# Six PSUM banks shared by two chains, a replanned opening with six weight slots, and one store wait moved to the end of SyncE's program

## The chip, the cores and the metric

The kernel runs on 1 core of one Trainium2 chip. The metric is device time in microseconds, the median of three runs: 3552.76 us for the kernel before (3549.59 to 3554.45).

The names of the engines in the profile are: PE for TensorE's matmuls, PEld for its weight loads, DVE for VectorE, ACT for ScalarE, POOL for GpSimd, SP for SyncE (SPq is SyncE's DMA queue).

## The reference, cut to what matters

The input x has 16 rows (sequences) of 512 tokens with 128 features. Two layers follow each other, each of the form "x plus attention times silu of a feed-forward".

```python
xn = layernorm(x)                                   # x: [16, 512, 128]
# layer 0: 16 heads of 8; each head has its own matrix in front of the scores
att = softmax((x_h @ w_att_val[h]) @ x_h.T / sqrt(8))
s   = (att @ (xn @ wv_w.T + wv_b)) @ out_w.T + out_b
e   = argmax(xn @ Wg + bg)                          # one of 8 experts for each token
x   = x + s * silu(gelu_tanh(xn @ W1[e]) @ W2[e])

xn = layernorm(x)
# layer 1: attention in windows of 32 (16 heads) and attention to 64 pooled latents (8 heads)
s = (sigmoid(gl) * local + sigmoid(gr) * (remote @ r_out_w)) @ w_out
# its feed-forward is a transformer of two layers of its own: shifted tokens, qkv,
# l2norm of q and k, rotary xpos, attention in windows of 64 (8 heads of 64),
# then layernorm and a gated gelu FFN
x = x + s * silu(transformer(xn))
```

All attention is within a row, so the 16 rows are independent of each other. Only the choice of the expert sorts tokens across rows.

## The kernel before

The kernel has two parts, with a barrier between them.

`opening()` (line 1915) computes the experts' outputs for all rows at once. GpSimd scatters the 64 token tiles into an order sorted by expert, by 64 indirect DMAs (line 646), each one `POOL DMA_INDIRECT` in the trace. Then 39 blocks of 256 slots each pass through: SyncE loads the block's tokens (line 632) when all scatters have landed (`m_sorted`), TensorE transposes them (`slots_T`, line 699), multiplies them by the expert's first matrix (`hidden`, line 709), ScalarE applies Gelu (line 752), TensorE multiplies by the second matrix (`outputs`, line 721), VectorE copies the transposed slots and the outputs (lines 858 and 864), and SyncE stores the result (line 630). The weights of block j, both matrices in one piece, are loaded by GpSimd (line 655) into slot j % 3 of `w_ring`; from block 3 on the load waits until the outputs of block j-3 are computed (`m_y`). Among the blocks, the same engines also do the head of row 0 (`head`: its layernorm, its queries and keys) and its attention of layer 0 (`a`). ScalarE's exponentials of that attention (line 1182) and its Gelus need different function tables, and each change between them is an `ACT_TABLE_LOAD` in the trace.

`rows()` (line 1948) takes the 16 rows through 18 stages, fully unrolled, as a pipeline: stage i does the attention of layer 0 of row i (stream `a`), the body of layer 1's attention of row i (`b`), the head of row i+1 (`head`), the first part of the inner transformer of row i-1 (`f`), and the end of row i-2 (`feed`, `finish`). No engine chooses its order at run time: each has its own queue, and the program writes it out. A stream yields a slot number ahead of each group of instructions; a table `TIMES[engine][stream]` gives each slot a planned time; stage i adds `STEP * i`; and `merge` sorts an engine's groups by planned time. So the tables set the order of every queue, and the planned step of a stage (178.945) is the planner's, not the chip's.

PSUM has eight banks. Each product of TensorE must `take` a bank (line 319) before it is written, and an engine reads it out ("empties" it). Products of `a`, `b` and `head` form one chain and use banks 0 to 2; products of `f` and `feed` form the other and use banks 4 to 6; banks 3 and 7 are accumulators. Within a chain product n gets bank n % 3, so `take` makes TensorE wait until product n-3 of its own chain is emptied. TensorE executes in order: while it waits, nothing behind it starts.

The attention of layer 0 works in groups of heads. A first pass (line 1097) gives scores whose maxima VectorE reduces (`nmax_a`, line 1237); ScalarE transposes them out as a row `mT_a`; SyncE loads that row into the stack of queries `Qst_a` (`max_to_stack`, line 1020); a second pass (line 1126) computes the scores again with the maximum subtracted, and ScalarE takes exponentials of them (line 1182); `values` (line 1113) multiplies by V. In layer 1, `values(u)` of `b_tensor` (line 1377) multiplies the transposed probabilities by V, for the latent units (u < 4) and the window units; the two forms differ:

```python
for n in range(4):
    if u < LH // 2:
        last = nc.tensor.matmul(acc_a[:, at + 18 * n:...], probT[:, n * P:(n + 1) * P], V_l[:, n, :], ...)   # L1387
        continue
    for w in range(P // WIN):                                                                               # L1393
        last = nc.tensor.matmul(acc_a[WIN * w:WIN * w + WIN, ...], probT[:, n * P + WIN * w:...], V, ...)
```

SyncE issues DMAs for all streams from one queue. At a row's end, `finish_sync` (line 1571) stores the row and then waits for that store:

```python
sp.dma_start(out[row, ...], x_f[:]).then_inc(f_stored, 16)   # L1574
yield LAYER_AT + DEPTH * LAYER
sp.wait_ge(*nth(r, f_stored, 16))                            # L1576
```

VectorE waits for `f_stored` by itself before it writes `x_f` again. Other names: `transposes` (line 500) is a helper, `fback` is the product of `feed` that turns its result back into tokens, and lines 1594 to 1611 are GpSimd's share of the inner transformer.

## Time and profile before

| | us |
|---|---|
| median of three runs | 3552.76 |
| the profiled execution, its own time | 3565.15 |
| its span in the trace | 3562.9 |
| mean granted TensorE clock over the span | 0.971 |
| opening (to the barrier), about | 391 |
| fourteen steady stages, 609.2 to 3332.7 | 2723.5 |

| engine | busy us | share |
|---|---|---|
| TensorE, matmuls | 3196.8 | 90% |
| TensorE, weight loads | 1939.6 | 54% |
| VectorE | 2429.9 | 68% |
| ScalarE | 2329.3 | 65% |
| GpSimd | 1256.6 | 35% |

All rows come from one profiled execution, on its own clock: a time such as 2117.07 is microseconds from the start of the span. An engine that waits for several semaphores is shown waiting for the one that came last. The granted clock is a share of 2.4 GHz: 1.00 is 2.4 GHz and 0.50 is 1.2 GHz. An `x32` in the timeline counts instructions of one group; a matmul of 32-bit numbers takes two of them or more. A group that is cut by the edge of a stretch shows fewer.

### The profile page before, as it was taken

What the parts mean: (1) busy time and instruction counts of PE and PEld (TensorE: products, weight loads), DVE (VectorE), ACT (ScalarE), POOL (GpSimd) and SP (SyncE); (2) the same over time, 40 slices, a digit from 0 to 9 for tenths busy, and PEclk for the clock granted to TensorE, in tenths of its full rate; (3) what the DMA queues carried; (4) which work ended last, traced back from release to release, by engine and by line L of the source; (5) the groups of instructions that cost most, each with busy time, mean ns of one, the idle gap of its engine ahead of it and who ended that gap; (6) DMA issues with size and microseconds to landing.
All of it is one profiled execution on the core that took longest, in us unless ns stands there. A gap on an engine that the chain in (4) does not pass through costs nothing.

```text
span 3562.9 us, 80372 instructions
## 1 busy us (share of the span) xinstructions
PE 3196.8 (90%) x32471; PEld 1939.6 (54%) x32472; DVE 2429.9 (68%) x5000; ACT 2329.3 (65%) x4738; POOL 1256.6 (35%) x799
## 2 busy tenths in 40 slices
PE   5788799999999999999999999999998999999976
PEld 4157545656464645555564646465554646464654
DVE  6521376868687786868686868778686868687643
ACT  1352257776777677777676776777676677777754
POOL 1711133333233434343332333343433333333433
PEclk9989779999999999999999999999999999999988
DMA  6235210101110101101010111010010101110000
GB/s 183 67 116 174 67 32 23 37 26 30 29 33 27 36 18 33 29 16 37 26 35 28 30 30 33 26 36 18 17 36 26 37 26 30 30 33 26 8 13 4
DMA packets 130445, 138.75 MB, mean 39 GB/s; under 512 B 17972, under 2 KB 112542, under 8 KB 129566
## 3 DMA queue, kind: packets, MB, share of 16 engines
q1 hardware_dynamic: 120368, 104.77, 11.3%
q0 software_dynamic: 9712, 28.85, 2.3%
q8 instruction: 262, 4.29, 0.5%
q14 instruction: 103, 0.84, 0.1%
HBM read 80.87 MB, written 35.39 MB: 33 GB/s over the span
## 4 chain that ended last, share of the span: by engine, by line
PE 63%; ACT 14%; DVE 6%; DMA 2%; issue 2%; POOL 1%; SPq 1%; ACTq 0%; POOLq 0%; DVEq 0%
PE bank L1679 5%; PE bank L1126 5%; PE bank L1113 5%; PE bank L1723 4%; PE bank L500 4%; PE bank L1097 4%; PE bank L1636 4%; ACT area L1741 3%; PE bank L1665 3%; PE bank L1646 3%; PE bank L1655 3%; PE bank L1374 3%; PE bank L1621 2%; PE bank L1729 2%; DVE nmax_a L1237 2%
## 5 line engine op out<-in xcount | busy, mean ns | idle before, releaser
L1182 ACT ACTIVATE prob_a<-bank 128x512 f32<-128x512 f32 x1024 | 580.7, 602 | 257.4 <-PE bank L1126 254.4
L1237 DVE TENSOR_REDUCE nmax_a<-bank 128x1 f32<-128x512 f32 x768 | 512.0, 686 | 144.1 <-PE bank L1097 138.6
L1588 POOL TENSOR_TENSOR rn<-ss,minus_half 128x16 f32<-128x16 f32 x128 | 403.4, 3152 | 387.0 <-DVE ss L1848 385.3
L1611 POOL TENSOR_TENSOR rs_f<-rs_f,minus_half 128x4 f32<-128x4 f32 x32 | 32.6, 1018 | 1167.9 <-DVE rs_f L975 1167.9
L1126 PE MATMUL bank<-Qst_a,Kst_a 74*128 74x512 bf16 x1024 | 387.4, 400 | 62.3 <-DMA Qst_a<-mT_a 32.2
L1594 POOL TENSOR_TENSOR turn_f<-turn_f 128x512 f32<-128x512 f32 x256 | 332.0, 1317 | 223.2 <-DVE turn_f L1853 223.2
L1741 ACT ACTIVATE area<-bank 128x512 f32<-128x512 f32 x640 | 356.5, 606 | 56.4 <-PE bank L1679 42.6
L1853 DVE TENSOR_TENSOR turn_f<-area,rotf 128x1024 f32<-128x1024 f32 x256 | 307.7, 1219 | 6.3 <-POOL area L1598 4.8
L1097 PE MATMUL bank<-Kst_a,Qst_a 72*128 72x512 bf16 x768 | 304.3, 396 | 7.4 <-ACT prob_a L1182 3.8
L1113 PE MATMUL bank<-prob_a,V_a 128*9 128x512 f32 x2048 | 281.2, 622 | 26.0 <-ACT prob_a L1182 22.9
L1860 DVE TENSOR_REDUCE nmax_f<-bank 128x4 f32<-128x512 f32 x256 | 168.7, 686 | 124.3 <-PE bank L1636 123.8
L1598 POOL TENSOR_TENSOR area<-turn_f,rn 128x1024 f32<-128x1024 f32 x128 | 243.4, 1902 | 18.4
L1126 PEld LDWEIGHTS bank<-Qst_a,Kst_a 74*128 74x128 bf16 x1024 | 96.6, 99 | 250.5 <-DVE nmax_a L1237 108.6
L1679 PE MATMUL bank<-wqkv_s,hT_f 128*128 128x512 f32 x384 | 179.7, 604 | 28.1 <-ACT hT_f L1741 20.5
L1547 DVE TENSOR_REDUCE max_b<-bank 128x8 f32<-128x512 f32 x192 | 131.4, 684 | 106.7 <-PE bank L1364 105.8
L1679 PE MATMUL bank<-wqkv_s,hT 128*128 128x512 f32 x384 | 197.8, 606 | 3.2 <-ACT V_f L1776 3.2
L1097 PEld LDWEIGHTS bank<-Kst_a,Qst_a 72*128 72x128 bf16 x768 | 75.3, 98 | 216.9 <-ACT prob_a L1182 155.5
L1723 PE MATMUL bank<-xnT_f,w_s 128*128 128x512 f32 (+1 forms) x384 | 182.9, 622 | 9.8 <-ACT prob_b L1819 5.9
L1226 DVE TENSOR_REDUCE nmax_a<-bank 128x1 f32<-128x512 f32 x256 | 162.9, 684 | 15.8 <-PE bank L1085 14.5
L1782 ACT ACTIVATE area<-bank 128x512 f32<-128x512 f32 x128 | 76.8, 600 | 143.6 <-PE bank L1621 143.5
L1621 PE MATMUL bank<-ident,area 128*128 128x128 f32 x1024 | 155.2, 280 | 16.6 <-POOL area L1598 8.9
L1846 DVE TENSOR_REDUCE ss<-area 128x16 f32<-128x1024 f32 x128 | 155.0, 1211 | 20.0 <-ACT area L1741 20.0
(288 smaller groups left out, 7075.0 us busy)
## 6 DMA issues: line engine op xcount, KB each, us to landing
Qst_a<-dq_a SPq DMA_DIRECT2D x192, 96.0 KB
Kst_a<-dk_a SPq DMA_DIRECT2D x192, 96.0 KB
dq_a<-prob_a SPq DMA_DIRECT2D x80, 128.0 KB
dk_a<-prob_a SPq DMA_DIRECT2D x48, 128.0 KB
area<-xs_d SPq DMA_DIRECT2D x39, 128.0 KB, 4.3
ys_d<-otok_f SPq DMA_DIRECT2D x39, 128.0 KB, 1.9
x_a<-in_x_in SPq DMA_DIRECT2D x16, 256.0 KB, 2.7
xs_d<-turn_f SPq DMA_DIRECT2D x4, 1024.0 KB, 10.0
```

What stands on the lines that cost most here:

```text
L1097: nc.tensor.matmul(bk.take(pe, f)[:], Qst_a[0:STACK, g % RING, j, t * P:(t + 1) * P], Kst_a[0:STACK, g % RING, j, :], start=True, stop=Tru ...
L1113: last = nc.tensor.matmul(acc_a[32 * j:32 * j + D0 + 1, :], V_a[:, k, 4 * g + j, :], prob_a[:, (4 * k + j) % PR_A, :], start=(k == 0), sto ...
L1126: nc.tensor.matmul(bk.take(pe, s)[:], Kst_a[:, g % RING, j, k * P:(k + 1) * P], Qst_a[:, g % RING, j, :], start=True, stop=True).then_inc( ...
L1182: nc.scalar.activation(dst, bk.full(act, product)[0:rows, :], func, **kw).then_inc(a_emptied["act"], 1)
L1237: nc.vector.tensor_reduce(out=nmax_a[:, g, t, j:j + 1], in_=bk.full(dve, f)[:], op=ALU.max, axis=AX.X, negate=True).then_inc(emptied, 1)
L1588: nc.gpsimd.tensor_tensor(rn[:, t % 2], ss[:, t % 2], minus_half[:], ALU.pow).then_inc(f_root, 1)
L1594: last = nc.gpsimd.tensor_tensor(cos[:, :, :, lo:lo + 32], cos[:, :, :, lo:lo + 32], sin[:, :, :, hi:hi + 32], ALU.add)
L1598: nc.gpsimd.tensor_tensor(qk_raw[:, t % 2].rearrange("p a (h d) -> p a h d", d=FD), turned[:, :, 0].rearrange("p a (h d) -> p a h d", d=FD ...
L1679: nc.tensor.matmul(fk.take(pe, (product, l, t))[:], (hT if l == 0 else hT_f)[:, t * P:(t + 1) * P], wqkv_s[:, l, n * INNER:(n + 1) * INNER ...
L1723: nc.tensor.matmul(fk.take(pe, (product, l, c))[0:n, :], w1_s[:, l, col:col + n], xnT_f[:], start=True, stop=True).then_inc(f_filled, 1)
L1741: ins = nc.scalar.activation(dst, fk.full(act, product)[rows, cols], func, **kw)
L1853: last = nc.vector.tensor_tensor(turned[:, a].rearrange("p c (h d) -> p c h d", d=FD), raw[:, a].rearrange("p (h d) -> p h d", d=FD).unsqu ...
```

## The change

It has five parts.

1. `finish_sync` loses its wait for the store. SyncE waits once, behind its last stage, for the store of the last row.
2. The four matmuls of a latent unit, each of 128 columns, become sixteen of 32 columns, in the loop of the window units.
3. Both chains take their products from the same six banks (0 to 2 and 4 to 6). A product's bank no longer follows from its number: strings of digits, `SEATS`, give each product of a stage a fixed bank. `held` remembers, over both chains, which product sat there last, and `take` waits for that one.
4. All of `TIMES` is new, with `STEP` at 177.917 in place of 178.945, so the queues of all engines are in another order.
5. The opening has tables for each engine, `OPEN`, in place of three short ones. `w_ring` has six slots in place of three; the three new ones lie in an area that is free only when all scatters have landed (`m_sorted`). The first three weight loads stand ahead of the 64 scatters, the rest behind a wait for `m_sorted`.

```diff
-STEP = 178.945
+STEP = 177.9173333        # (all tables of TIMES new)
-OPEN_TIMES = ((0, 1000), (0, 1000))
-H0_TIMES = ((0, 1, 6, 9.5, 12, 15.9, 16, 30), (0.5, 14.2, 44, 52, 56, 70, 82.5, 99))
-A0_TIMES = ((14, 15, 106, 113), (99, 100, 200, 205))
+OPEN = {"sync": {"open": ..., "head": ..., "a": ...}, "gpsimd": ..., "tensor": ..., "scalar": ..., "vector": ...}
+SEATS = {
+    "a": "254203542054321052043524034510511415123514045345035030102525035230214135243515300531031003"
+          "4513421403035420250352105113200",
+    "b": "331035134113500030533454325534522200",
+    "head": "54501230315415320432",
+    "f": "150451305243052304031214124341450420024254245301445324051152302420342030532035420311432412"
+          "4311412041201312",
+    "feed": "033345204"}
...
+    def seat(self, product):
+        return self.number[product] % len(self.tiles) if self.seats is None else self.seats[product[1]]
     def bank(self, product):
-        return self.tiles[self.number[product] % len(self.tiles)]
+        return self.tiles[self.seat(product)]
...
         self.taken += 1
-        n = self.number[product] - len(self.tiles)
-        for semaphore, value in self.outs[self.plan[n]].values() if n >= 0 else ():
+        seat = self.seat(product)
+        for semaphore, value in self.held.get(seat, {}).values():
             pe.wait_ge(semaphore, value)
+        self.held[seat] = self.outs[product]
...
+        w_ring += [area[:, n * 2 * HX:(n + 1) * 2 * HX] for n in range(1, half_tiles * E // (2 * HX))]
+        WS = len(w_ring)
...
-            pool.wait_ge(m_pos, 1)
+            pool.wait_ge(m_pos, 2)
+            for j in range(WS_EARLY):
+                weights(j)
             for n in range(TILES):
                 nc.gpsimd.indirect_dma_start(out=xs_d, ...).then_inc(m_sorted, 16)
-            for j in range(NBLK):
-                yield block_slot(j) - 3
-                if j == 0:
-                    pool.wait_ge(m_pos, 2)
-                if j >= 3:
-                    pool.wait_ge(m_y, j - 2)
-                nc.gpsimd.indirect_dma_start(out=w_ring[j % 3], ...).then_inc(m_w[j % 3], 16)
+            for j in range(WS_EARLY, NBLK):
+                yield block_slot(j - WS_EARLY) - 3
+                if j == WS_EARLY:
+                    pool.wait_ge(m_sorted, 16 * TILES)
+                if j >= WS:
+                    pool.wait_ge(m_y, j - WS + 1)
+                weights(j)
...
                 for n in range(4):
-                    if u < LH // 2:
-                        last = nc.tensor.matmul(acc_a[:, at + 18 * n:at + 18 * n + 18], probT[:, n * P:(n + 1) * P], V_l[:, n, :], ...)
-                        continue
-                    i, tp = divmod((u - LH // 2) // 2, 2)
                     for w in range(P // WIN):
-                        V = V_b[:, 4 * (2 * tp + n // 2) + w, 2 * (2 * i + u % 2) + n % 2, :]
+                        if u < LH // 2:
+                            V = V_l[:, n, :]
+                        else:
+                            i, tp = divmod((u - LH // 2) // 2, 2)
+                            V = V_b[:, 4 * (2 * tp + n // 2) + w, 2 * (2 * i + u % 2) + n % 2, :]
                         last = nc.tensor.matmul(acc_a[WIN * w:WIN * w + WIN, at + 18 * n:at + 18 * n + 18], ...)
...
             sp.dma_start(out[row, :, :]..., x_f[:]).then_inc(f_stored, 16)
-            yield LAYER_AT + DEPTH * LAYER
-            sp.wait_ge(*nth(r, f_stored, 16))
...
+            shared, held = [*banks[0:3], *banks[4:7]], {}
+            seats = {product: int(seat) for p, row in ((plan_a, SEATS["a"]), ...) for (_, product, _), seat in zip(p, row)}
-            b_all, f_all = (Banks(tiles, filled, in_order(...))
-                            for tiles, filled, p in ((banks[0:3], a_filled, plan), (banks[4:7], f_filled, plan_f)))
+            b_all, f_all = (Banks(shared, filled, in_order(...), seats, held) for filled, p in ((a_filled, plan), (f_filled, plan_f)))
...
                     merge(*(timed(times, stream, STEP * i) for i in stages for given, times, stream in stage(i) if given))
+                    sp.wait_ge(*nth(B - 1, f_stored, 16))
```

Some orders that the new tables give, found by merging them: in ScalarE's queue of the opening the last two groups of row 0's heads have their 32 exponentials in 19 groups between the blocks' Gelus, where the old tables give 9. In TensorE's queue the first block's transposes stand right behind the first passes of row 0's second group, and row 0's remaining attention is spread over all 39 blocks. In SyncE's queue of a stage, the store of `finish_sync` is planned at -39.5 and the load of the maxima's row of the last group at -27.9 (before: -43.2 and -20.8).

## Rows read from the trace of the kernel before

**Rows 1.** The page's first part: each engine's busy time in the span.
```profile
PE 3196.8 (90%) x32471; PEld 1939.6 (54%) x32472; DVE 2429.9 (68%) x5000; ACT 2329.3 (65%) x4738; POOL 1256.6 (35%) x799
```

**Rows 2.** Windows (columns: us, busy by engine, granted clock, DMA): steady state, quiet stage.
```profile
609.20:3332.70 2723.50, 2548.12 (x27356) 1511.77 (x27352) 2035.58 (x4047) 1961.10 (x4047) 1003.57 (x602) 0.99 0.11 29
1973.40:2165.80 192.40, 180.78 (x1962) 107.37 (x1954) 145.56 (x290) 139.91 (x289) 71.64 (x44) 1.00 0.12 29
```

**Rows 3.** TensorE's waits, 609.2 to 3332.7: who ended them, total, times, longest.
```profile
PE bank L1126 <- DMA Qst_a<-mT_a: 29.9, 14, 3.3
...
PE bank L1126 <- DVE nmax_a L1237: 16.4, 42, 0.6
...
PE bank L1679 <- ACT V_f L1776: 8.9, 28, 0.5
PE bank L1327 <- ACT kT_b L1440: 6.3, 14, 0.5
PE bank L1723 <- ACT prob_b L1819: 5.9, 14, 0.7
```

**Rows 4.** Timeline of one stage: start, duration, instruction, [idle before, releaser].
```profile
2116.98 0.60 SPq L1574 DMA_DIRECT2D out<-x_f  x1
2117.07 0.59 ACT L1182 ACTIVATE mT_a<-bank 8x512 bf16<-8x512 f32 x1 [0.75 <-PE bank L500]
...
2119.76 0.69 SPq L1020 DMA_DIRECT2D Qst_a<-mT_a  x1
...
2121.77 0.82 PE L1126 MATMUL bank<-Qst_a,Kst_a 74*128 74x512 bf16 x3 [1.36 <-DMA Qst_a<-mT_a]
```

**Rows 5.** Windows right after the stall, in three of seven such stages.
```profile
759.10:762.50 3.40, 3.40 (x14) 2.46 (x13) 0.69 (x1) 2.19 (x5) 0.00 (x0) 0.50 0.00 0
953.60:960.40 6.80, 6.39 (x26) 3.53 (x26) 0.69 (x1) 4.19 (x8) 0.00 (x0) 0.50 0.00 0
3288.30:3291.70 3.40, 3.40 (x15) 2.40 (x14) 0.69 (x1) 2.63 (x6) 0.00 (x0) 0.51 0.00 0
```

**Rows 6.** Timeline of TensorE: one latent unit and one window unit.
```profile
2005.38 0.60 PE L1374 MATMUL bank<-ident,prob_a 128*128 128x128 f32 x4
2005.82 0.96 PE L1387 MATMUL bank<-V_l,og_a 128*128 128x18 f32 x8
2006.63 0.63 PE L1646 MATMUL bank<-ident,area 128*128 128x128 f32 x4
...
2008.66 0.66 PE L1374 MATMUL bank<-ident,prob_b 128*128 128x128 f32 x4
2009.25 0.45 PE L1393 MATMUL bank<-V_b,oT_a 128*32 128x18 f32 x32
2009.63 0.61 PE L1355 MATMUL bank<-win,ident_bf 128*128 128x256 bf16 x4
```

**Rows 7.** Windows of the opening: all expert blocks, and row 0's exponentials among them.
```profile
148.40:391.30 242.90, 195.07 (x1183) 151.31 (x1182) 53.75 (x130) 95.36 (x140) 56.42 (x60) 0.93 0.42 137
181.90:246.00 64.10, 52.90 (x288) 35.54 (x289) 10.83 (x32) 46.52 (x58) 5.62 (x6) 0.84 0.26 85
```

**Rows 8.** TensorE's waits in the opening, 181.9 to 391.3.
```profile
PE bank L709 <- issue: 20.7, 19, 1.6
```

**Rows 9.** Timeline: the last of GpSimd's scatters, and the first block on TensorE.
```profile
173.36 0.96 POOL L646 DMA_INDIRECT xs_d<-area,pos  x1 [0.30 <-issue]
...
181.90 0.66 PE L699 MATMUL bank<-ident,area 128*128 128x128 f32 x2 [10.18 <-DMA area<-xs_d]
```

**Rows 10.** Timeline of ScalarE: a table load and the activation behind it.
```profile
188.15 1.28 ACT L752 ACT_TABLE_LOAD   x1
189.44 0.60 ACT L752 ACTIVATE turn_f<-bank 128x512 f32<-128x512 f32 x1
```

**Rows 11.** Timeline of one stage: a product of the feed-forward chain and its reader.
```profile
2126.43 0.66 PE L500 MATMUL bank<-ident,hT_f 128*128 128x128 f32 x4
...
2129.77 1.37 DVE L979 TENSOR_SCALAR xn_b<-bank,mv_f,rs_f 128x128 f32<-128x128 f32 x4 [1.13 <-POOL rs_f L1611]
```

More of the change, by code:

```diff
@@ L82 @@
-            "feed": ((6.8, 7.8),
-                     (-109.504, -108.504))},
-        "tensor": {
[7 rows of a table removed]
+                     (14.2, 15.2)),
+            "open": ((15, 22, 29, 36, 82, 165, 169.9, 174.8, 179.7, 184.6, 189.5, 194.4, 199.3, 204.2, 209.1,
+                      214, 218.9, 223.8, 228.7, 233.6, 238.5, 243.4, 248.3, 253.2, 258.1, 263, 267.9, 272.8,
+                      277.7, 282.6, 287.5, 292.4, 297.3, 302.2, 307.1, 312, 316.9, 321.8, 326.7, 331.6, 336.5,
+                      368.1),
+                     (15, 22, 29, 36, 82, 142.79978, 181.49021, 218.10635, 223.46816, 260.50098, 260.72401,
+                      269.97926, 313.34182, 341.66471, 395.81445, 497.29213, 594.46113, 692.30626, 1066.40473,
+                      1089.5611, 1126.84812, 1127.25117, 1377.71353, 1407.33758, 1466.13865, 1466.14065,
+                      1466.14265, 1534.97214, 1625.01186, 1631.34899, 1793.32842, 1822.79279, 1822.80436,
+                      1822.80636, 1822.95573, 1823.41482, 1824.8091, 1826.7602, 1987.33523, 2001.55719,
+                      2021.33136, 2708.56037))},
@@ L290, with __init__ @@
 class Banks:
-    def __init__(self, tiles, filled, plan):
+    def __init__(self, tiles, filled, plan, seats=None, held=None):
         self.tiles, self.filled = tiles, filled
+        self.seats, self.held = seats, {} if held is None else held
         self.number, self.outs = {}, {}
@@ L517, in mixer_kernel @@
         m_hot, m_ranks, m_pos, m_sorted = sem("m_hot"), sem("m_ranks"), sem("m_pos"), sem("m_sorted")
-        m_w, m_xs, m_ys = ([sem(f"{n}{i}") for i in range(k)] for n, k in (("m_w", 3), ("m_xs", 4), ("m_ys", 2)))
+        m_w, m_xs, m_ys = ([sem(f"{n}{i}") for i in range(k)] for n, k in (("m_w", 6), ("m_xs", 4), ("m_ys", 2)))
         m_slotT, m_slotT_out, m_hid, m_gelu, m_y, m_y_out = (
@@ L641, in open_gpsimd, with weights @@
                 nc.gpsimd.tensor_tensor(m_rs[:, c % 2, 1, :], m_rs[:, c % 2, 0, :], m_half[:], ALU.pow).then_inc(m_rstd, 1)
+            def weights(j):
+                nc.gpsimd.indirect_dma_start(
+                    out=w_ring[j % WS], out_offset=None, in_=W12,
+                    in_offset=bass.IndirectOffsetOnAxis(ap=m_offs[:, j:j + 1], axis=0)).then_inc(m_w[j % WS], 16)
             yield 82
             pool.wait_ge(m_filled, 16 * len(range(0, SLOTS * E // P, 4 * T)))
-            pool.wait_ge(m_pos, 1)
+            pool.wait_ge(m_pos, 2)
+            for j in range(WS_EARLY):
+                weights(j)
             for n in range(TILES):
@@ L708, in hidden @@
                     ps = banks[5 + c // 2]
-                    last = nc.tensor.matmul(ps[:, (c % 2) * SLOT:(c % 2 + 1) * SLOT], w_ring[j % 3][:, c * P:(c + 1) * P],
+                    last = nc.tensor.matmul(ps[:, (c % 2) * SLOT:(c % 2 + 1) * SLOT], w_ring[j % WS][:, c * P:(c + 1) * P],
                                             slotT_ring[:, j % 2], start=True, stop=True)
@@ L1915, in opening @@
         def opening():
-            bk = Banks(banks[0:3], a_filled, in_order((0.0, A0_TIMES, plan_a, a_emptied), (0.0, H0_TIMES, plan_head, h_emptied)))
+            bk = Banks(banks[0:3], a_filled, in_order((0.0, OPEN["tensor"]["a"], plan_a, a_emptied),
+                                                     (0.0, OPEN["tensor"]["head"], plan_head, h_emptied)))
             with nc.Block() as block:
@@ L1966, in rows @@
             stages = range(B + 2)
-            b_all, f_all = (Banks(tiles, filled, in_order(*(entry for i in stages for entry in p(i))))
-                            for tiles, filled, p in ((banks[0:3], a_filled, plan), (banks[4:7], f_filled, plan_f)))
+            shared, held = [*banks[0:3], *banks[4:7]], {}
+            seats = {product: int(seat) for p, row in ((plan_a, SEATS["a"]), (plan_b, SEATS["b"]), (plan_head, SEATS["head"]),
+                                                       (plan_x, SEATS["f"]), (plan_y, SEATS["feed"]))
+                     for (_, product, _), seat in zip(p, row, strict=True)}
+            b_all, f_all = (Banks(shared, filled, in_order(*(entry for i in stages for entry in p(i))), seats, held)
+                            for filled, p in ((a_filled, plan), (f_filled, plan_f)))
             bk, fk = ([Stage(b, i) for i in stages] for b in (b_all, f_all))
```

109 lines of the change are left out of this document (67 added, 42 removed), and 333 rows, old and new, of tables (OPEN, TIMES).

## The prediction

> **What bounds the kernel now.** I read the page's busy times first: TensorE is busy for 3196.8 us of the 3562.9 us span, the next engine for 2429.9 [rows 1]. So the question is what TensorE does while it is not computing. The windows by stage come next. From 609.2 to 3332.7 us the kernel runs its steady state, fourteen stages of 194.5 us, with TensorE busy for 2548.1 of 2723.5 us: 175.4 us idle, 12.5 a stage. A quiet stage takes 192.4 us, with TensorE busy for 180.8 [rows 2]. DVE (2035.6 of the 2723.5 us) and ScalarE (1961.1) have room, so a stage is TensorE's own work plus its waits.
>
> Who ends those waits is told by the waits of TensorE over the same stretch [rows 3]. The longest entry is a DMA: the load of the maxima's row into the query stack, 29.9 us in 14 waits, one a stage. The timeline of one stage shows why it is late [rows 4]. ScalarE has the row ready at 2117.07 + 0.59 = 2117.66. SyncE had issued the output store at 2116.98 and, by line 1576, waits there until the store has landed; it issues the row's load only at 2119.76. The load lands about 2.0 us later, and TensorE, idle for 1.36 us by then, starts at 2121.77. In seven of the fourteen stages the granted clock falls from full to half right after this stall, for 3.4 us in five of them and for 6.8 in two [rows 5]. A second family in the waits is bank waits: a product can't be written because the product three places earlier in its chain has not been read out (16.4, 8.9, 6.3 and 5.9 us, 37.5 in all [rows 3]). The rest are waits for data, which the change doesn't touch by itself.
>
> The opening, before the steady state, has its own limits. From 148.4 to 391.3 us TensorE is busy for 195.1 of 242.9 us at a mean clock of 0.93 [rows 7]. Its largest wait there is at the line of the hidden products, 20.7 us in 19 waits [rows 8]. The view names no releaser; the line waits for the transposed slots, which VectorE copies out well before, and for the expert's weights, so I put it down to the weights: three weight slots let a block's load start only when the block three earlier is done.
>
> **The change part by part.**
>
> **SyncE's wait for the store** leaves line 1576 and stands once at the end of the program. With it gone, the row's load would go out at about 2117.7 and land near 2119.7. TensorE reached the matmul that needs it at 2121.77 - 1.36 = 2120.41 [rows 4]; what covers the load then is its work from 2117.3 to 2120.4, and without that cover the load costs up to its 2.0 us. So the whole 29.9 us should go. What is late next is the drain of ScalarE's exponentials, which come every 0.6 us. Nobody else needs the wait: VectorE has its own on the store before it writes over the tile. The half-clock stretches come to 5 x 3.4 + 2 x 6.8 = 30.6 us; at half speed half of that is lost, 15.3 us. I take both, 45 us; the other end is 30, if the clock still falls for other reasons.
>
> **The latent values** (line 1387) are cut from one matmul of 128 columns into four of 32, the form that line 1393 already has. A latent unit goes from 2005.82 to the next start at 2006.63, 0.81 us; a window unit from 2009.25 to 2009.63, 0.38 us [rows 6]. That would be 0.43 us a unit. But the transposes ahead of them differ: four take 0.44 us ahead of the latent unit (2005.38 to 2005.82) and 0.59 ahead of the window unit (2008.66 to 2009.25), so entering the narrow form costs 0.15. I take 0.28 us. With 4 units in each of 16 bodies: 64 x 0.28 = 18 us, between 18 and 64 x 0.43 = 27.5. All of it lies on TensorE, which is the bound.
> The Trainium skill, TensorEngine Tiling (Array Packing), section Tiling Modes, Key Properties, says that changing the tiling mode drains the engine; it speaks against this edit. The 0.15 us above is where the trace agrees, and by it the gain is 18 instead of 27.5 us, still no loss.
>
> **Six banks for both chains.** Only the 37.5 us of bank waits can be won outright. The queues of all engines are reordered at the same time (the planner's stage length goes from 178.945 to 177.917, where the chip takes 194.5), which can win or lose waits for data. The trace can't show that. Bounds: all bank waits gone, 37, and as much again out of the data waits, 75 in all; on the other side all of it given back by new waits, plus 37. I take half of the bank waits, 19 us, since the nearest rows are waits of 0.5 us each, which a few tenths of earlier release end.
>
> **The opening.** Three weight loads now go ahead of the 64 scatters on GpSimd, and each issue there takes 0.30 + 0.96 = 1.26 us [rows 9]: the scatter ends 3.8 us later, and the first expert block starts at 181.9 + 3.8 = 185.7. In the new order of TensorE's queue that block's first transposes stand right behind the work of 148.4, so TensorE idles from there, and all its remaining work, 195.1 us, comes after 185.7. A mean clock of 0.93 [rows 7] means 14% of 242.9 us at half speed, 34 us; busy for 0.8 of them, TensorE lost half of 27, 14 us, which a queue with weights always at hand should win back: 181. So the blocks would end at 185.7 + 181 = 367 us without any stall, against 391.3. Against that stands ScalarE: the new order puts the 32 remaining exponentials in 19 groups between the blocks' Gelus, the old one in 9, and each group costs two table loads of 1.28 us [rows 10]. From 181.9 to 246.0, where the nine lie now, TensorE idles for 64.1 - 52.9 = 11.2 us [rows 7], 1.2 a group; 19 x 1.2 = 24 us would end the blocks at 391. I take the middle, 379: a gain of 12 us. Bounds: a gain of 24 (no stall), and a loss of 17: by the clock of 0.84 in the same row (32% of 64.1 us at half, busy for 0.83 of it, half lost, 8.5 us) a group costs (11.2 + 8.5) / 9 = 2.2 us, 19 of them 42, and the end is 409.
> The trace has the next activation 1.29 us after the load starts [rows 10], so a switch costs its load alone. The Trainium skill, ScalarE: Activation LUTs, section What ACT_TABLE_LOAD costs, counts 2.66 us for a switch with its drain; the trace disagrees. By 2.66 the 38 switches would be an estimated 101 us of ScalarE instead of 49, and the opening would gain nothing.
>
> **Nothing** for the rest: the last stages and the first, where three banks idle beside one chain, and the final wait, which the last row had before too.
>
> Sum: 45 + 18 + 19 + 12 = 94 us. The profiled execution took 3565.15 us (its span and 2.3 around it), so 3471. The median of the runs is 12.4 lower; the stores of the profiled one may simply have landed later. Set against the median, 3552.76, the same sum gives 3459. I take 3460.
>
> **The rivals.**
> First, the plan pays in full: every bank wait goes, as much again of the data waits, and the opening runs without stalls. That is 56 us more from the banks and 12 from the opening: 3392. For it: the waits recur identically, 14 or a multiple of 14 times [rows 3], so an order can remove them. Against it: the planner's own step falls by 1.03 us a stage only.
> Second, the load of the row comes early and something else is late. TensorE's next wait behind it, for ScalarE's exponentials, takes over half of the 45 us, the banks give nothing and the opening nothing: 3460 + 22 + 19 + 12 = 3513. For it: in the stretch after the row, TensorE waits for an exponential or its bank again and again. Against it: that wait is there already, behind the stall.
> Third, slower: coupled banks. The feed-forward's product fback is written at 2126.43 and held until VectorE, which waits for GpSimd's root, has read it out at 2129.77 + 1.37 = 2131.14 [rows 11]: 4.7 us, twice a stage. Today the attention chain doesn't see this bank. With shared banks, a product of attention that is seated behind it waits, and in-order TensorE with it. If both holds lie open in all 15 stages that is 15 x 9.4 = 141 us: 3601. It decides against the gain from 6.3 us a stage (94 / 15). Against it: the seats are chosen by a plan that knows the hold.
> Fourth, the opening ends later, at the loss of 17 us: 3460 + 29 = 3489.
>
> **How the numbers follow.** The forecast has 0.45, the plan in full 0.17, the handed-on wait 0.22, the coupled banks 0.10, the bad opening 0.06. The range should leave out no more than 0.2: the coupled banks, and the outer half of the first rival; it goes from 3385 to 3530: the upper end is the second rival with the opening's loss of 17 us. A measurement of this kernel tells about 0.2% (7 us) from no change. Faster by more: all but the coupled banks and a sliver, 0.87; within: 0.03; slower: 0.10.
>
> **What would show it.** In the profile after, TensorE's waits should have no entry for the row's load above 5 us over the fourteen stages, with the store and the load issued within 1 us of each other where they meet; the half-clock stretches should be under five; latent units should last 0.3 to 0.4 us; the mean stage should be near 189 us. TensorE should have no waits for weights in the opening, and its last block should end near 379 us. Wrong: a new large wait of TensorE for a bank of the other chain, a stage over 194 us, or an opening that ends after 391.

## The result, and the profile after

The changed kernel takes 3431.43 us (median of 8 runs, 3419.78 to 3440.88), the kernel before, run beside it, 3550.46 (3547.47 to 3560.54). The ratio is 0.9662, with a 95% interval from 0.9643 to 0.9681: 119 us less, 3.4%. The forecast was 3460 with a range from 3385 to 3530. The time lies in the range, but most of the steps behind it had other sizes than I gave them, and they made up for each other, which was luck; the experiments below take that apart.

The profiled execution took 3435.3 us with a span of 3433.5, 129.4 less than the span before. I cut both spans at the first matmul of the second pass of rows 1, 2 and 15 (486.4, 675.7 and 3203.9 us before; 458.7, 642.1 and 3087.4 after). Up to row 1 the change is 27.7 us shorter, from row 1 to row 2 by 5.9, over the 13 stages between row 2 and row 15 by 82.9, and behind that by 12.9 (359.0 against 346.1).

The page's first part, after, which answers to [rows 1]:

```profile
PE 3112.6 (91%) x34007; PEld 1887.2 (55%) x34008; DVE 2467.9 (72%) x5000; ACT 2338.3 (68%) x4758; POOL 1261.8 (37%) x799
```

TensorE is busy for 84 us less. The windows of the 13 stages (us, busy time and count of PE, PEld, DVE, ACT, POOL, granted clock, DMA share, GB/s), first of before, then of after with the opening's blocks, which answer to [rows 2, 7]:

```profile
675.70:3203.90 2528.20, 2366.46 (x25405) 1403.83 (x25402) 1892.31 (x3771) 1820.33 (x3757) 931.83 (x560) 0.99 0.11 29
```

```profile
642.10:3087.40 2445.30, 2318.44 (x26653) 1373.84 (x26652) 1931.32 (x3772) 1808.30 (x3757) 935.62 (x560) 1.00 0.11 30
148.40:371.00 222.60, 180.13 (x1185) 146.90 (x1183) 53.05 (x132) 119.51 (x161) 58.80 (x62) 1.00 0.49 145
```

A stage takes 188.1 us in place of 194.5. Of the 82.9 us, 48.0 are busy time of TensorE (2366.5 to 2318.4) and 34.9 are idle time (161.7 to 126.9). The opening's blocks have 1.00 in the clock column, where they had 0.93, but that isn't so from their start: the column's first stretch below 1.00 in this trace is at 374.1 us, and the rows say otherwise before that. Passes of 512 columns start 0.43 us apart right behind the first block's transposes, and 0.22 apart later:

```profile
187.14 0.63 PE L1332 MATMUL bank<-Qst_a,Kst_a 74*128 74x512 bf16 x1
187.57 0.63 PE L1303 MATMUL bank<-Kst_a,Qst_a 72*128 72x512 bf16 x1
...
206.61 0.38 PE L1332 MATMUL bank<-Qst_a,Kst_a 74*128 74x512 bf16 x1
206.83 0.38 PE L1303 MATMUL bank<-Kst_a,Qst_a 72*128 72x512 bf16 x1
```

In the run with free seats below, the same passes are 0.43 us apart as well (185.56 to 186.41), and there the column has 0.50. So the change's blocks run at half clock up to about 196 us, and at full clock from there to their end.

TensorE's waits over the 13 stages, after, the longest first; they answer to [rows 3]:

```profile
PE bank L1882 <- ACT hT_f L1944: 17.8, 13, 1.4
PE bank L1824 <- POOL area L1801: 15.3, 31, 0.7
PE bank L1824 <- ACT area L1993: 11.4, 13, 0.9
...
PE bank L1598 <- DVE rem_b L1730: 10.6, 10, 1.1
...
PE bank L1332 <- DVE nmax_a L1443: 6.5, 4, 1.7
```

The row's load, first in [rows 3], is not in the list at all. Of the four entries that I had counted as bank waits, three are gone and nmax_a has fallen from 15.2 (over the same 13 stages) to 6.5 us. In their place stand others: at L1824 for GpSimd's area, which is data, and at L1598 until VectorE has read the accumulator out into rem_b, so that the next units can write there. The accumulators' banks are not among the six.

SyncE in one stage (start, duration, instruction), which answers to [rows 4]:

```profile
2013.58 0.62 SPq L1226 DMA_DIRECT2D Qst_a<-mT_a  x1
...
2016.20 0.61 SPq L1779 DMA_DIRECT2D out<-x_f  x1
2034.72 0.69 SPq L1226 DMA_DIRECT2D Qst_a<-mT_a  x1
```

The store of the row (line 1779) now goes out 18.5 us ahead of the load of the last group's maxima, 2.8 to 4.7 before. The latent unit, which answers to [rows 6]: 0.45 us on the row and 0.38 to the next start, as the window units.

```profile
2104.99 0.65 PE L1580 MATMUL bank<-ident,prob_b 128*128 128x128 f32 x4
2105.58 0.45 PE L1598 MATMUL bank<-V_l,og_a 128*32 128x18 f32 x32
2105.96 0.27 PE L1858 MATMUL bank<-V_s,prob_f 128*64 128x65 f32 x1
```

The first block of the opening, which answers to [rows 9], and TensorE's waits from there to the end of the blocks (186.7 to 371), which answer to [rows 8]:

```profile
186.69 0.66 PE L905 MATMUL bank<-ident,area 128*128 128x128 f32 x2 [36.81 <-DMA area<-xs_d]
```

```profile
PE bank L905 <- DMA area<-xs_d: 38.9, 3, 36.8
PE bank L915 <- ACT turn_f L958: 1.3, 2, 1.0
```

TensorE stands idle for 36.8 us ahead of the first block, and after that it hardly waits. Of the 38.9 us in the second fence, 36.8 are that one wait; the weights have no entry.

### The profile page after: what moved, and what is told of

It reads as the page before. It is cut to its first block, busy times and chain, and to the rows that moved or that the text cites. A ratio compares the mean times of both kernels' runs of the same rounds, so it can differ in the third digit from the quotient of the medians.

```text
span 3433.5 us, 83502 instructions
## 1 busy us (share of the span) xinstructions
PE 3112.6 (91%) x34007; PEld 1887.2 (55%) x34008; DVE 2467.9 (72%) x5000; ACT 2338.3 (68%) x4758; POOL 1261.8 (37%) x799
## 4 chain that ended last, share of the span: by engine, by line
PE 46%; DVE 22%; ACT 9%; POOL 5%; issue 4%; DMA 2%; SPq 2%; POOLq 0%; ACTq 0%; DVEq 0%
PE bank L1882 5%; PE bank L1319 4%; DVE turn_f L2056 4%; PE bank L698 4%; PE bank L1926 3%; ACT prob_a L1388 3%; PE bank L1303 3%; PE bank L1332 3%; DVE nmax_a L1443 3%; PE bank L1868 3%; PE bank L1858 2%; DVE nmax_f L2063 2%; DVE ss L2049 2%; PE bank L1849 2%; PE bank L1580 2%
## 5 line engine op out<-in xcount | busy, mean ns | idle before, releaser
L1388 ACT ACTIVATE prob_a<-bank 128x512 f32<-128x512 f32 x1024 | 564.4, 607 | 189.8 <-PE bank L1332 185.1
L1443 DVE TENSOR_REDUCE nmax_a<-bank 128x1 f32<-128x512 f32 x768 | 502.4, 685 | 162.0 <-PE bank L1303 161.0
L1791 POOL TENSOR_TENSOR rn<-ss,minus_half 128x16 f32<-128x16 f32 x128 | 377.8, 2952 | 272.3 <-DVE ss L2051 270.3
L1797 POOL TENSOR_TENSOR turn_f<-turn_f 128x512 f32<-128x512 f32 x256 | 324.3, 1286 | 206.2 <-DVE turn_f L2056 206.2
L1332 PE MATMUL bank<-Qst_a,Kst_a 74*128 74x512 bf16 x1024 | 379.7, 390 | 18.3 <-ACT prob_a L1388 9.5
L1944 ACT ACTIVATE area<-bank 128x512 f32<-128x512 f32 x640 | 350.0, 603 | 62.1 <-PE bank L1882 55.0
L1801 POOL TENSOR_TENSOR area<-turn_f,rn 128x1024 f32<-128x1024 f32 x128 | 267.5, 2090 | 19.0 <-POOL turn_f L1797 0.9
L1824 PE MATMUL bank<-ident,area 128*128 128x128 f32 x1024 | 163.1, 286 | 45.2 <-POOL area L1801 28.3
L1432 DVE TENSOR_REDUCE nmax_a<-bank 128x1 f32<-128x512 f32 x256 | 162.9, 684 | 19.7 <-PE bank L1291 18.2
L1824 PEld LDWEIGHTS bank<-ident,area 128*128 128x128 f32 x1024 | 120.4, 147 | 95.4 <-issue 48.9
L1993 ACT ACTIVATE prob_f<-bank,nmax_f 128x128 f32<-128x128 f32 x512 | 144.1, 396 | 35.2 <-DVE nmax_f L2063 35.2
```

The lines of the kernel that those rows point to most:

```text
L1332: nc.tensor.matmul(bk.take(pe, s)[:], Kst_a[:, g % RING, j, k * P:(k + 1) * P], Qst_a[:, g % RING, j, :], start=True, stop=True).then_inc( ...
L1388: nc.scalar.activation(dst, bk.full(act, product)[0:rows, :], func, **kw).then_inc(a_emptied["act"], 1)
L1443: nc.vector.tensor_reduce(out=nmax_a[:, g, t, j:j + 1], in_=bk.full(dve, f)[:], op=ALU.max, axis=AX.X, negate=True).then_inc(emptied, 1)
L1791: nc.gpsimd.tensor_tensor(rn[:, t % 2], ss[:, t % 2], minus_half[:], ALU.pow).then_inc(f_root, 1)
L1797: last = nc.gpsimd.tensor_tensor(cos[:, :, :, lo:lo + 32], cos[:, :, :, lo:lo + 32], sin[:, :, :, hi:hi + 32], ALU.add)
L1824: last = nc.tensor.transpose(ps[:, c * P:(c + 1) * P], qk_raw[:, t % 2, a, c * P:(c + 1) * P], ident[:])
```

## The experiments

All ratios are to the kernel before, timed in the same series, with 95% intervals; "us" is the ratio's difference from 1 times 3550.

**One part alone: the wait for the store.**

```diff
             sp.dma_start(out[row, :, :]..., x_f[:]).then_inc(f_stored, 16)
-            yield LAYER_AT + DEPTH * LAYER
-            sp.wait_ge(*nth(r, f_stored, 16))
...
+                    sp.wait_ge(*nth(B - 1, f_stored, 16))   # behind the last stage
```

> The kernel before (3550 us), with SyncE's wait for the store moved to the end of its program and nothing else. The prediction's step: the row's load goes out about 2 us earlier, TensorE's wait for it (27.0 us in 13 stages) falls under 5 us, and the stretches at half clock behind it go too: 30 to 45 us less, 3505 to 3520. Rival, handed on: TensorE waits for ScalarE's exponentials in its place, the gain is about 22 us: near 3528, with the entry of L1126 for prob_a or nmax_a grown by 10 us or more.

3523.22 us, ratio 0.9903 (0.9888 to 0.9918): 34 us less. Its 13 stages, and four of TensorE's waits in them:

```profile
666.20:3160.50 2494.30, 2356.23 (x25405) 1395.99 (x25403) 1893.30 (x3771) 1819.00 (x3757) 932.46 (x560) 1.00 0.11 29
```

```profile
PE bank L1677 <- ACT hT_f L1739: 16.7, 13, 1.3
PE bank L1126 <- DVE nmax_a L1237: 15.2, 39, 0.6
PE bank L1113 <- ACT prob_a L1182: 14.7, 39, 0.5
...
PE bank L1126 <- DMA Qst_a<-mT_a: 1.1, 2, 0.7
```

The row's load falls from 27.0 to 1.1 us, and the other entries are what they were before, to a few tenths (nmax_a 15.2 in both kernels over 13 stages). Nothing is handed on. Busy time falls by 10.2 us: the trace has 10.2 us at half clock in these stages, 37.4 before. The prediction's step holds in the old order, near its lower end.

**The same wait, put back into the changed kernel.**

```diff
-            "finish": ((14.7, 15.7), (-39.45796, -38.45796))},
+            "finish": ((14.7, 131), (-39.45796, -30.458))},
...
+            yield LAYER_AT + DEPTH * LAYER
+            sp.wait_ge(*nth(r, f_stored, 16))
-                    sp.wait_ge(*nth(B - 1, f_stored, 16))
```

> The changed kernel (3431 us), with SyncE's wait for the store put back between the store and the load of the maxima's row. Theory of the order: in the new order that load is issued 18.5 us after the store, and the store lands in 3 to 5 us, so the wait is over before anyone needs it: within 0.2%, 3424 to 3438, and no entry for the row's load in TensorE's waits. Rival, the prediction's step: the removal of the wait is what gains 30 to 45 us, so putting it back gives 3461 to 3476.

3435.34 us, 0.9651 (0.9634 to 0.9667): the same as the changed kernel. In the change, the removed wait is worth nothing; the new order of SyncE's queue alone has taken the load out from behind the store.

**One part alone: the narrow latent products.**

```diff
-                    if u < LH // 2:
-                        last = nc.tensor.matmul(acc_a[:, at + 18 * n:...], probT[:, n * P:(n + 1) * P], V_l[:, n, :], ...)
-                        continue
                     for w in range(P // WIN):
+                        if u < LH // 2:
+                            V = V_l[:, n, :]
```

> The kernel before, with the latent products of values cut into four of 32 columns and nothing else. The prediction's step: 64 units x 0.28 us = 18 us less, up to 64 x 0.43 = 27.5: 3523 to 3532. Rival: in the old order a product or a reader next to it is late anyway, and the time on TensorE turns into waits: within 7 us of 3550.

3550.95 us, 0.9977 (0.9958 to 0.9996): 8 us less. Its 13 stages, and its new entries among the waits:

```profile
667.00:3192.00 2525.00, 2354.79 (x26652) 1379.65 (x26650) 1893.29 (x3771) 1820.31 (x3757) 932.37 (x560) 0.99 0.11 29
```

```profile
PE bank L1085 <- DMA Kst_a<-dk_a: 7.0, 5, 2.5
...
PE bank L1097 <- DMA Kst_a<-dk_a: 2.2, 6, 0.6
```

TensorE's busy time falls by 11.7 us against before, although these stages have 51.0 us at half clock and before had 37.4; half of the 13.6 between them, 6.8, is lost. So the cut saves 18.5 us in 52 units, 0.36 each, between the 0.28 and 0.43 of the prediction. But idle time rises from 161.7 to 170.2: TensorE now reaches the first pass (L1085) before the stack of keys is loaded, 7.0 us in place of no entry. The saving is real, and about half of it is given back at a transfer that TensorE now reaches too early.

**The narrow products taken out of the changed kernel** (the diff above, reversed).

> The changed kernel with the latent products back in one matmul of 128 columns. In the old order the narrow form saved 13.9 us of TensorE's time in 13 stages and the whole kernel 8. Theory, price 0.28 us a unit: 18 us longer than the changed kernel, ratio to the kernel before 0.9713. Rival, the trace of the changed kernel by itself (busy time of the latent lines 21 us less in 13 stages): 26 us longer, 0.9735. Second rival: the new order has a wait of VectorE (rem_b) behind these products, which hides the difference: 0.967 to 0.969.

3443.33 us, 0.9682 (0.9658 to 0.9706): 7 us above the changed kernel, with intervals that overlap. The second rival, that the new order hides most of the difference, fits best. The two traces have 23.9 us at half clock each in their 13 stages: TensorE's busy time is 17.5 us lower with the narrow products (2335.9 to 2318.4, 0.34 a unit), and its idle time 15.1 higher (111.8 to 126.9). But rem_b, which the rival names, has 6.9 of these 15.1 (3.7 to 10.6); the loads of the stack of keys have 5.8, from no entry.

**One part alone: the opening.** The new tables `OPEN`, the six slots and the three early loads, in the kernel before.

> The kernel before, with the new opening alone (tables for each engine, six weight slots, three loads ahead of the scatters). In the changed kernel's trace row 1 starts 21.8 us earlier than before (386.7 against 408.5). If that is the opening's own, the time falls by 20 to 24 us: 3526 to 3531. Rival, the prediction's size: 12 us, 3538, with the rest owed to the new order of the first stages. Second rival: the table loads make it later, 3550 to 3567.

3531.55 us, 0.9926 (0.9913 to 0.9939): 26 us less. **And the old opening in the changed kernel:**

> The changed kernel with the old opening (three short tables, three weight slots). The opening alone brought the kernel before from 1 to 0.9926. If it adds, the ratio here is 0.9662 + 0.0074 = 0.9736, 26 us longer than the changed kernel. Rival: the gain of the opening in the changed kernel is partly the new order's of the first stages, and this run loses less: 0.970 or below.

3455.56 us, 0.9726 (0.9703 to 0.9749): 23 us above the changed kernel. The opening's gain is its own and adds.

**The slots without the tables:**

```diff
-        m_w, m_xs, m_ys = (... for n, k in (("m_w", 3), ("m_xs", 4), ("m_ys", 2)))
+        m_w, m_xs, m_ys = (... for n, k in (("m_w", 6), ("m_xs", 4), ("m_ys", 2)))
+        w_ring += [area[:, n * 2 * HX:(n + 1) * 2 * HX] for n in range(1, half_tiles * E // (2 * HX))]
             # open_gpsimd as in the change; OPEN_TIMES, H0_TIMES, A0_TIMES stay
```

> The kernel before with six weight slots and its three loads ahead of the scatters, but the old tables of the opening. The opening as a whole gave 0.9926. If the gain is the slots' alone (20.7 us of waits at the hidden products, and the clock that fell behind them): 0.991 to 0.994, with the first block near 178 and TensorE idle ahead of it for some 14 us instead of 37. Rival, the tables carry it: the slots alone give 0.997 or more, because the exponentials of row 0 still stand in front of the blocks and set their pace. Third: 0.990 or less, then the new tables, with TensorE idle for 37 us ahead of the first block, cost what the slots give beyond.

3531.24 us, 0.9922 (0.9905 to 0.9940): the same as the whole opening. Its one large wait among the blocks:

```profile
PE bank L707 <- DMA area<-xs_d: 11.5, 3, 9.9
```

The longest single one, 9.9 us, is the wait ahead of the first block, where the new tables have 36.8; the weights have no entry here either. The old tables stay in this run, so the 20.7 us at the hidden products [rows 8] were a wait for weights, and the slots with their early loads end it. In the old stages' order the tables gain nothing measurable over the slots.

**One part alone: six banks.** The kernel before in its old order; each product takes the bank that fell free first in the trace of the kernel before.

```diff
+        if self.seats is not None:
+            self.seats[product] = int(SEAT_PLAN[len(self.seats)])   # a digit for each product of all stages
-        n = self.number[product] - len(self.tiles)
-        for semaphore, value in self.outs[self.plan[n]].values() if n >= 0 else ():
+        seat = self.seat(product)
+        for semaphore, value in self.held.get(seat, {}).values():
             pe.wait_ge(semaphore, value)
+        self.held[seat] = self.outs[product]
```

> The kernel before, old order, with six banks shared by both chains and nothing else; each product gets the bank that fell free first in the trace of the kernel before. The prediction's step: of the 34.8 us of bank waits in 13 stages (entries nmax_a at L1126, V_f, kT_b, prob_b) at least half goes: 17 to 35 us less in the steady state, ratio 0.990 to 0.995. Rival, coupled banks: the product fback holds its bank for 4.7 us and now stops attention too: 1.000 or more, with new entries for a bank of the other chain. Third: the bank waits go, but in-order TensorE meets the next data wait (exponentials, maxima) instead: 0.997 to 1.000.

3466.06 us, 0.9748 (0.9726 to 0.9771): 90 us less, far beyond every expectation. Its 13 stages, and its first two waits:

```profile
658.00:3115.20 2457.20, 2334.61 (x25405) 1398.79 (x25403) 1891.64 (x3771) 1808.83 (x3757) 931.85 (x560) 1.00 0.11 30
```

```profile
PE bank L1182 <- DMA Qst_a<-mT_a: 27.1, 13, 3.5
PE bank L1169 <- ACT prob_a L1238: 21.5, 52, 0.5
```

The 13 stages are 71.0 us shorter. Idle time falls by 39.1 (161.7 to 122.6), and the entries of V_f, kT_b, prob_b and nmax_a are gone; one for exponentials has grown from 14.6 to 21.5. Busy time falls by 31.9, which I hadn't expected at all. Some 10 us of that is the clock (17.0 us at half, 37.4 before). The rest shows in the timeline. The same instructions of TensorE, first before, then with six banks (start, duration, instruction, [idle before, releaser]):

```profile
2039.69 0.38 PE L1126 MATMUL bank<-Qst_a,Kst_a 74*128 74x512 bf16 x1
2039.91 0.38 PE L1097 MATMUL bank<-Kst_a,Qst_a 72*128 72x512 bf16 x1
2040.60 0.39 PE L1126 MATMUL bank<-Qst_a,Kst_a 74*128 74x512 bf16 x1 [0.31 <-ACT s_n L1440]
2041.09 0.39 PE L1097 MATMUL bank<-Kst_a,Qst_a 72*128 72x512 bf16 x1
2041.40 0.39 PE L1126 MATMUL bank<-Qst_a,Kst_a 74*128 74x512 bf16 x1
2041.68 0.39 PE L1097 MATMUL bank<-Kst_a,Qst_a 72*128 72x512 bf16 x1
2042.26 0.39 PE L1126 MATMUL bank<-Qst_a,Kst_a 74*128 74x512 bf16 x1 [0.19 <-DVE nmax_a L1237]
2042.91 0.39 PE L1097 MATMUL bank<-Kst_a,Qst_a 72*128 72x512 bf16 x1 [0.26 <-ACT prob_a L1182]
2043.13 0.60 PE L500 MATMUL bank<-ident,xn_b 128*128 128x128 f32 x4
...
2045.38 0.39 PE L1097 MATMUL bank<-Kst_a,Qst_a 72*128 72x512 bf16 x1
```

```profile
1983.78 0.38 PE L1182 MATMUL bank<-Qst_a,Kst_a 74*128 74x512 bf16 x1
1984.00 0.38 PE L1153 MATMUL bank<-Kst_a,Qst_a 72*128 72x512 bf16 x1
1984.21 0.38 PE L1182 MATMUL bank<-Qst_a,Kst_a 74*128 74x512 bf16 x1
1984.69 0.39 PE L1153 MATMUL bank<-Kst_a,Qst_a 72*128 72x512 bf16 x1
1984.91 0.38 PE L1182 MATMUL bank<-Qst_a,Kst_a 74*128 74x512 bf16 x1
1985.18 0.39 PE L1153 MATMUL bank<-Kst_a,Qst_a 72*128 72x512 bf16 x1
1985.49 0.39 PE L1182 MATMUL bank<-Qst_a,Kst_a 74*128 74x512 bf16 x1
1985.72 0.38 PE L1153 MATMUL bank<-Kst_a,Qst_a 72*128 72x512 bf16 x1
1986.17 0.63 PE L556 MATMUL bank<-ident,xn_b 128*128 128x128 f32 x4
...
1988.68 0.39 PE L1153 MATMUL bank<-Kst_a,Qst_a 72*128 72x512 bf16 x1
```

Before, this takes 5.69 us (2039.69 to 2045.38), with six banks 4.90 (1983.78 to 1988.68). Where nothing waits, two of these matmuls start 0.22 us apart, though each lasts 0.38 on the row: they overlap in the pipeline. Starts 0.31 or 0.49 us apart are waits too, but the row of 0.39 covers all or most of the gap, so no idle time is shown. Only three gaps, 0.76 us in all, are listed before; and the releasers beside them (s_n, prob_a) are readers of banks that I had taken for data.

The same holds over all products. From the semaphore events of the traces I took, for each product, the time from the release of its bank to the end of its fill. In these 13 stages of the kernel before, it is under 0.5 us for 322 of 3796 products (0.45 is the least, about the fill by itself); with six banks and free seats for 140; with the change's strings for 185. The last expectation below has 0 for six banks, which is a miscount: that trace lacks one event ahead of the stages, so that each fill was taken for the next product's. Such waits are still among the rows above, as at 1984.69 and 1985.49. What they cost can be read from the starts. Where one of these passes directly follows another at full clock, the starts were, summed up over the 13 stages, 54.0 us further apart than 0.22 us each, and only 26.9 of them are idle time; with six banks it is 10.9 and 2.5. So some 19 us of the fall in busy time are waits that looked busy. Behind row 15's second pass, too, the run with six banks is shorter: 342.1 us, against 349.9 to 359.0 in the six traces with the old order and three banks for each chain.

**Three parts: no wait, narrow products, new opening.**

> The kernel before with three of the five parts: no wait for the store, narrow latent products, the new opening; own banks and the old order stay. If the parts add up as their single runs did (ratios 0.9903, 0.9977 and 0.9926): 0.981 of the kernel before, about 69 us less, and the other half of the change's gain (0.9662 for all) belongs to the shared banks and the new order together. Rival: the narrow products, which were partly given back at the loads of the stacks behind the store's wait, pay in full once that wait is gone: 0.977 or less. Second rival: the opening's gain is lost in front of the first stage: 0.986 or more.

3489.91 us, 0.9824 (0.9799 to 0.9848): 62 us. The parts add (0.9806 from the single runs), within the interval.

**Four parts: these and six banks with free seats.** All of the change but the new order of the stages.

> All of the change but the new order of the stages: no wait for the store, narrow latent products, the new opening, and six shared banks with each product in the bank that fell free first (planned from the trace of the run with six banks alone). If the parts add (0.9824 for three, 0.9748 for the banks): 0.957 of the kernel before, below the changed kernel's 0.9662, and the new order of the stages costs some 30 us. Rival: with the banks free, the waits that the other parts removed were partly covered already, and the time comes out at the changed kernel's, 0.963 to 0.969: the new order is worth nothing beside the banks. Second rival: above 0.970, the new order earns 15 us or more.

3401.37 us, 0.9572 (0.9554 to 0.9590): 152 us less than before, and 32 below the changed kernel. The parts add to within their intervals. Its two longest waits in 13 stages:

```profile
PE bank L1352 <- ACT prob_a L1421: 21.5, 52, 0.5
PE bank L1324 <- DMA Kst_a<-dk_a: 17.8, 10, 4.3
```

The second is what is late next: with everything else out of the way, the loads of the stacks of keys are reached early, 17.8 us in 10 waits.

**The same with the old tables of the opening:**

> The kernel of four parts with the old tables of the opening and the six slots (the new order of the stages and the new tables of the opening are left off). It differs from the run of four parts by the opening's tables alone, so its ratio should stand to that one's as the run of six slots alone stands to 0.9926: equal within 0.002 if the slots carry the opening's gain, 0.004 or more above if the tables do.

3415.80 us, 0.9606 (0.9590 to 0.9622), 0.0034 above. Expected were 0.002 or 0.004, so this lies between: here the tables may bring some 12 us, which they didn't in the old kernel. The first matmul of row 1's second pass comes earlier with the new tables in both (446.5 against 458.5 us here, 452.7 against 458.9 in the old kernel), but a trace is one execution. That stays open.

**The changed kernel with free seats in its own order.**

```diff
-            seats = {product: int(seat) for p, row in ((plan_a, SEATS["a"]), ...) ...}
+            seats = {}        # filled by take() from SEAT_PLAN, planned from the changed kernel's trace
```

> The changed kernel with its new order, but each product in the bank that fell free first in the changed kernel's own trace, in place of the repeating strings. The run of four parts in the old order gave 0.9572, the changed kernel 0.9662; they differ by the order of the stages and by how seats are chosen. Theory, the seats: with the strings, 185 of 3796 products of the steady state were filled within 0.5 us of their bank's release (322 before, 0 in the run with six banks alone), so free seats give 0.961 or less. Rival, the order: what TensorE waits for in the changed kernel is data (GpSimd's area 15.3 us, rem_b 10.6), so free seats give 0.964 to 0.968.

3410.99 us, 0.9611 (0.9590 to 0.9632): 18 us below the changed kernel. So of the 32 us between the change and the four parts, 18 belong to the strings of seats, which repeat in every stage. The passes say the same: their starts are 34.1 us further apart than 0.22 each in the change, and 14.2 with free seats (81 products filled within 0.5 us of the release, in place of 185). The other 14 would be the new order's, but that is only as sure as two intervals that meet at 0.9590, and the traces don't show it: the 13 stages take 2434.6 us in the new order and 2442.8 in the run of four parts, which has 41.0 us at half clock there against 13.7.

## Why the prediction was right, and where its steps were not

The sum was 45 + 18 + 19 + 12 = 94 us. Measured alone, the parts give 34 + 8 + 90 + 26 = 158, four together 152, and the new order with its strings takes 32 back: 120. That the total fell in the range is luck: one term was 71 us too small and another 14, two were 21 too large together, and a cost of 32 was missing.

- **What bounds the kernel**: right. TensorE's own work plus its waits set the stage, and the parts that shortened either shortened the time, if by less than their own size where another wait grew.
- **The wait for the store**, 45 with a lower end of 30: 34 alone (one run says so), nothing in the change (the other run). The step that failed is "the row's load would go out at about 2117.7": it took the old order, where the load stands next behind the store. In the new one 18.5 us lie between. The planned times didn't tell it: they put store and load 22.5 us apart before, where the chip had 2.8 to 4.7, and 11.5 after. The rival that something else is late next is refuted: no other entry moved. That the stretches at half clock go with the stall, 15 of the 45 us, isn't shown. They fell from 37.4 to 10.2 us in the run without the wait, but the run of three parts, which hasn't the wait either, has 37.5 in its 13 stages, and the run with six banks alone, which has it in full, 17.0. In the change 23.8 are left, in six stretches of 3.4 and 6.8 us, where I had asked for fewer than five.
- **The narrow products**, 18: 8 alone. The price of a unit was right (0.36 us, between 0.28 and 0.43). The step that failed is "all of it lies on TensorE, which is the bound": half of it met the load of the stack of keys. The Trainium skill, TensorEngine Tiling (Array Packing), section Tiling Modes, Key Properties, says that a change of mode drains the engine; the 0.07 us between 0.43 and 0.36 (0.09 to 0.34, in the changed kernel) is all that the traces leave for that.
- **Six banks**, 19 with a bound of 37 for the bank waits and 75 in all: 90 alone. This is the term that was mis-sized most, by three readings. I counted four entries, and s_n, area and prob_a were bank waits as well, at least in part. I counted idle time only, and 22 us of busy time (31.9 less the clock) went as well, 19 of them waits under rows that look busy. And the sentence "Nothing for the rest: the last stages" failed: the drain behind row 15's second pass gained 8 to 17 us. The Trainium skill, Perfetto Trace Analysis, section Optimizing Tensor Performance, Matmuls, asks for independent matmul groups to rotate through different banks, so that emptying overlaps with the next group; the run with six banks agrees, with 90 us.
- **The new order**, counted at nothing: it costs 32 us with the strings, of which 18 are the strings'; whether the order itself costs the other 14 isn't sure. The bounds I gave it (a loss of 37) held that.
- **The opening**, 12: 26 alone, 22 on the trace up to the first instruction of the stages (408.5 to 386.7). The first block came at 186.7 (predicted 185.7), the idle time ahead of it was there, and the blocks ended at 368.8, where the bound without any stall was 367. What failed is the price of 1.2 us for each of ScalarE's groups. The loads of tables did double, to 39 among the blocks from 19 (line, engine, operation, count, busy us, mean ns, idle before), but TensorE waited for the Gelus for 1.3 us in all:

```profile
L958 ACT ACT_TABLE_LOAD x20 | 25.7, 1283 | 0.6 <-PE bank L927 0.3
L1388 ACT ACT_TABLE_LOAD x19 | 24.4, 1283 | 9.1 <-PE bank L1332 8.9
```

The 11.2 us of idle time between 181.9 and 246, from which the price came, were waits for ScalarE indeed: 5.0 for exponentials, 4.2 for Gelus and 1.6 for og_a. But they didn't grow with the number of groups. The weights were not among them; all of their 20.7 us lay behind 246. A second step failed beside it, that weights always at hand win back the lost clock: between 186 and 246 us there were 17.0 us at half clock before, with six slots and the old tables there are 17.0 too, and with the new tables there are none between 196 and 246. By the Trainium skill's 2.66 us for a switch (ScalarE: Activation LUTs, section What ACT_TABLE_LOAD costs) the opening would have gained nothing by the prediction's estimate; the loads last 1.28 us here and the opening gained 22.
- **The rivals**: coupled banks didn't happen, in either order; no wait of TensorE for fback's reader is in the lists of the change or of six banks alone. The plan in full came closest in time with six banks and free seats, but by another way.

## What to carry to other kernels

A list of waits counts what the profile shows as idle; where matmuls overlap in the pipeline, a short wait for a bank hides under a row that looks busy, so compare the distance of starts with the shortest one of the same pair, or the fill of each product with its bank's release. Buffers that two chains can share are worth planning from a trace (each product into the one that fell free first), and that was worth more here than every other part. Time each part alone and all but one together: a sum that comes out right can hide a part that costs.

## What the runs showed of the hardware that I had not expected

Two matmuls of 512 columns on bf16 start 0.22 us apart while each has 0.38 us on its row, so a row's length is no measure of the engine's rate. In the kernel before, six of the nine stretches at half clock in these 13 stages began within 2 us of the end of the wait for the row's load [rows 4, 5]. Another stall can stand there as well: in the run of three parts, without that wait, three stretches of 6.8 us each began 1.5 to 2.5 us behind a wait for the load of the stack of keys (1.0 to 2.3 us), and the other five, of 3.4 us each, have no such wait close before them. So taking one stall away doesn't tell how much time at half clock goes with it. Ahead of the first expert block TensorE idles for 36.8 us in the change. Behind that, passes of 512 columns start 0.43 us apart, twice the 0.22 of full clock, for some 10 us, while the clock column of that trace still says 1.00; so the distance of starts is also a test of the clock column.
